# xLSTM cell block on one core: x turned by VectorE from 32x32 squares moved by DMA, in place of TensorE transposes

### What is the reference?

```python
x = x + 0.5 * ffn(layernorm(x))          # P = x@U1; H = gelu(P@V1 + b1); Q = H@U2; Q@V2 + b2
x = x + mlstm(layernorm(x))
x = x + 0.5 * ffn(layernorm(x))

def mlstm(x):                            # 8 heads, key width 32, value width 64
    q, k, v, o = x@Wq.T, x@Wk.T, x@Wv.T, x@Wog.T
    i, f = 15*tanh((x@Wi.T+bi)/15), 15*tanh((x@Wf.T+bf)/15)
    # per token t:
    m_new = max(f_t + m, i_t)
    C = exp(f_t+m-m_new) * C + exp(i_t-m_new) * outer(k_t, v_t)
    n = exp(f_t+m-m_new) * n + exp(i_t-m_new) * k_t
    h_t = (q_t/sqrt(32) @ C) / (max(abs(q_t/sqrt(32) @ n), exp(-m_new)) + 1e-6)
    return (sigmoid(o) * (layernorm(h)*ln_w + ln_b)) @ Wout.T
```

### Which lines change?

From step 3 on, x is turned in the cell as it is in the feed-forward phases. x is loaded four steps ahead, its statistics and normalisation are computed three steps ahead (statistics before the second `normalise`, normalisation before the second residual), SyncE then moves its squares with 16 DMAs into `moved`, and one step later VectorE transposes within squares back into the x buffer. `xt_hi` and `xt_lo` are made from that buffer, at the same places of the step as before, from SBUF in place of PSUM. `moved` takes the room of the separate residual buffer, so the residual is loaded into `y_out` itself, after the store of the step before has landed. Tokens of steps 0 to 2 are still turned on TensorE.

```diff
@@ -620,7 +620,13 @@
         d_wide = sb("d_wide", [P, H, TOK])
         d_scratch = nc.dram_tensor("cell_d_scratch", [H, TOK], F32, kind="Internal").ap()
         x_ln = this.x[:, :, :].rearrange("p (u c) d -> p u c d", u=2)
-        x_res, y_out = weights["out_buffer"][:, 0:2], weights["out_buffer"][:, 2:4]
+        y_out, moved = weights["out_buffer"][:, 0:2], weights["out_buffer"][:, 2:4]
+        SQ = 32
+        squares = moved.rearrange("p j (k a i) -> p (j k) a i", a=P // SQ, i=SQ)
+        by_k = moved.rearrange("p j (k t) -> p k j t", k=KD)
+        squares_of = [x_ln[:, u].rearrange("p j (k a i) -> p (j k) a i", a=P // SQ, i=SQ) for u in range(2)]
+        xf = [x_ln[:, u].rearrange("p j d -> p (j d)").rearrange("p (k t) -> p k t", k=KD) for u in range(2)]
+        MOVES = 16 * (P // SQ) ** 2
         xt_hi, xt_lo = sb("xt_hi", [P, KD, TOK], F32R), sb("xt_lo", [P, KD, TOK], F32R)
         stats, mv, veps, rstd = sb("stats", [P, 2, 6]), sb("mv", [P, 2, 2]), sb("veps", [P, 2]), sb("rstd", [P, 2])
         q_s = sb("q_s", [P, G, TOK])
@@ -664,7 +670,7 @@
             e_done wt_done s_done a_done n_done new_done new_copied den_step h_done c_done keep_c_done keep_c_turned bd_done
             h_stats_raw h_stats_done h_veps_done h_rstd_done h_scaled_done ho_done
             hot_mm hot_hi_done hot_lo_done y_mm y_done res_loaded
-            q_written k_written q_stacked k_stacked"""
+            q_written k_written q_stacked k_stacked squares_moved"""
         S = {k: sem(k) for k in names.split()}
         ln_loaded = [sem("ln_loaded0"), sem("ln_loaded1")]
         CHAIN = 12
@@ -682,13 +688,13 @@
 
 
             front(At(0, 0))
-            step(At(0, 0), True, True)
+            step(At(0, 0), True, True, True, True)
             with eng.Fori(0, NS // 2 - 2) as pair:
                 for u in (1, 2):
-                    step(At(pair, u), True, True)
-            step(At(0, NS - 3), True, True)
-            step(At(0, NS - 2), True, False)
-            step(At(0, NS - 1), False, False)
+                    step(At(pair, u), True, True, True, False)
+            step(At(0, NS - 3), True, True, False, False)
+            step(At(0, NS - 2), True, False, False, False)
+            step(At(0, NS - 1), False, False, False, False)
 
         @block.sync
         def _(sp):
@@ -699,7 +705,7 @@
                 sp.dma_start(x_ln[:, n.parity], part(n, src)).then_inc(ln_loaded[n.parity], 16)
 
             def load_res(n):
-                sp.dma_start(x_res[:, :, :], part(n, src)).then_inc(S["res_loaded"], 16)
+                sp.dma_start(y_out[:, :, :], part(n, src)).then_inc(S["res_loaded"], 16)
 
             def write_parts(n, split, parts, scratch, written):
 
@@ -732,18 +738,29 @@
                 sp.dma_start(d_wide[:, :, :].rearrange("p h t -> p (h t)"), d_scratch.rearrange("h t -> (h t)").partition_broadcast(P))\
                     .then_inc(S["d_wide_loaded"], 16)
 
-            def step(n, res, ln):
+            def move_squares(n):
+
+                sp.wait_ge(S["xn_done"], n.count(2, 2))
+                for a in range(P // SQ):
+                    for b in range(P // SQ):
+                        sp.dma_start(squares[b * SQ:(b + 1) * SQ, :, a], squares_of[n.parity][a * SQ:(a + 1) * SQ, :, b])\
+                            .then_inc(S["squares_moved"], 16)
+
+            def step(n, res, ln, third):
                 if res:
                     write_both(n + 1)
                     spread_d(n + 1)
                     sp.wait_ge(S["s_done"], n.count(4, 4))
                     read_both(n + 1)
                 if ln:
-                    sp.wait_ge(S["turned"], (n + 1).count(2, 2))
-                    load_ln(n + 3)
+                    sp.wait_ge(S["xt_lo_done"], (n + 2).count(2, 2))
+                    load_ln(n + 4)
                 sp.wait_ge(S["y_done"], n.count(2, 2))
                 sp.dma_start(part(n, dst), y_out[:, :, :]).then_inc(stored, 16)
+                if third:
+                    move_squares(n + 3)
                 if res:
+                    sp.wait_ge(stored, n.count(16, 16))
                     load_res(n + 1)
 
             sp.wait_ge(*stored_before)
@@ -753,15 +770,17 @@
             write_both(At(0, 0))
             spread_d(At(0, 0))
             read_both(At(0, 0))
+            sp.wait_ge(S["turned"], 4)
+            load_ln(At(0, 3))
             with sp.Fori(0, NS // 2 - 2) as pair:
                 for u in range(2):
-                    step(At(pair, u), True, True)
+                    step(At(pair, u), True, True, True)
             for n in range(NS - 4, NS):
                 if n == NS - 2:
-                    sp.wait_ge(S["turned"], 2 * NS)
+                    sp.wait_ge(S["xt_lo_done"], 2 * NS)
                     sp.wait_ge(stored, 16 * (NS - 2))
                     following.load(sp, next_view)
-                step(At(0, n), n + 1 < NS, n + 3 < NS)
+                step(At(0, n), n + 1 < NS, n + 4 < NS, n + 3 < NS)
 
         @block.gpsimd
         def _(pool):
@@ -813,11 +832,13 @@
                 out_gate(n, 0, first=True)
                 out_gate(n, 1, first=True)
 
-            def step(n, ahead, ln_ahead):
-                if ln_ahead:
+            def step(n, ahead, ln_ahead, third, first):
+                if first:
                     x_rstd(n + 2)
                 spread(n, 0)
                 h_rstd_of(n, 0)
+                if third:
+                    x_rstd(n + 3)
                 if not ahead:
                     following.deviation(nc, pool)
                 h_rstd_of(n, 1)
@@ -836,6 +857,13 @@
                 for b in range(2):
                     act.wait_ge(S["turned"], n.count(2, b + 1))
                     nc.scalar.activation(xt_hi[:, 2 * b:2 * b + 2], xt_bank[b][:, :], ACT.Copy).then_inc(S["xt_hi_done"], 1)
+
+            def turn_from_squares(n):
+                act.wait_ge(S["og_mm"], n.count(2))
+                for b in range(2):
+                    act.wait_ge(S["turned"], n.count(2, b + 1))
+                    nc.scalar.activation(xt_hi[:, 2 * b:2 * b + 2], xf[n.parity][:, 2 * b:2 * b + 2], ACT.Copy)\
+                        .then_inc(S["xt_hi_done"], 1)
 
             def gate_low(n):
                 act.wait_ge(S["gates_done"], n.count(1, 1))
@@ -959,8 +987,10 @@
                 else:
                     for i in NEXT_PARTS[6:]:
                         staging.high(act, i)
-                if ln_ahead:
+                if first:
                     turn(n + 2)
+                elif ln_ahead:
+                    turn_from_squares(n + 2)
                 if ahead:
                     og_evac(n + 1, 1)
                     og_finish(n + 1, 1)
@@ -995,6 +1025,19 @@
                     dve.wait_ge(S["xt_hi_done"], n.count(2, b + 1))
                     ks = slice(2 * b, 2 * b + 2)
                     nc.vector.tensor_tensor(xt_lo[:, ks], xt_bank[b][:, :], as_f32(xt_hi[:, ks]), ALU.subtract)\
+                        .then_inc(S["xt_lo_done"], 1)
+
+            def turn_squares(n):
+                dve.wait_ge(S["squares_moved"], (n + -3).count(MOVES, MOVES))
+                for b in range(2):
+                    ks = slice(2 * b, 2 * b + 2)
+                    nc.vector.transpose(xf[n.parity][:, ks].rearrange("p k (j t) -> p k j t", j=2), by_k[:, ks]).then_inc(S["turned"], 1)
+
+            def turn_from_squares(n):
+                for b in range(2):
+                    dve.wait_ge(S["xt_hi_done"], n.count(2, b + 1))
+                    ks = slice(2 * b, 2 * b + 2)
+                    nc.vector.tensor_tensor(xt_lo[:, ks], xf[n.parity][:, ks], as_f32(xt_hi[:, ks]), ALU.subtract)\
                         .then_inc(S["xt_lo_done"], 1)
 
             def gate_add(n):
@@ -1144,9 +1187,8 @@
             def residual(n, c):
                 if c == 0:
                     dve.wait_ge(S["res_loaded"], n.count(16, 16))
-                    dve.wait_ge(stored, n.count(16))
                 dve.wait_ge(S["y_mm"], n.count(2, c + 1))
-                nc.vector.tensor_tensor(y_out[:, c], wb[c][:, :], x_res[:, c], ALU.add).then_inc(S["y_done"], 1)
+                nc.vector.tensor_tensor(y_out[:, c], wb[c][:, :], y_out[:, c], ALU.add).then_inc(S["y_done"], 1)
 
             def first_norm(n):
                 for j in range(2):
@@ -1179,17 +1221,19 @@
                     return
                 exponents(n, 1)
                 attend(n, 0, 0)
-                if ln_ahead:
+                if first:
                     x_stats(n + 2)
                 q_low(n + 1)
                 attend(n, 0, 1)
-                if ln_ahead:
+                if first:
                     x_moments(n + 2)
                 k_low(n + 1)
                 gate_chain(n + 1)
                 attend(n, 1, 0)
-                if ln_ahead:
+                if first:
                     x_norm(n + 2)
+                elif ln_ahead:
+                    turn_squares(n + 2)
                 normalise(n, 0)
                 cols_evac(n + 1)
```

(10 more changed lines are left out.)

### What does the profiler show before the change?

How to read it: one execution, slowest core, us unless ns; L and a number is a source line. 1 busy time by engine, 2 the same in 40 slices (tenths; PEclk the granted TensorE clock), 3 DMA queues, 4 the chain that set the end, 5 groups by cost and what they waited for, 6 DMA issues and landing times. The chain is left out here.

```text
span 2035.0 us, 36748 instructions
## 1 busy us (share of the span) xinstructions
PE 1980.6 (97%) x11520; PEld 1681.7 (83%) x11520; DVE 1678.0 (82%) x3301; ACT 1229.3 (60%) x2444; POOL 585.2 (29%) x655
## 2 busy tenths in 40 slices
PE   6999999997999999999999999999997999999998
PEld 4788888886988888888988888888885777777777
DVE  7888888875888888888888888888887888888875
ACT  5878888784544444453544444444543877778776
POOL 3212222201242424242433434242423221222210
PEclk9999999999999999999999999999997999999999
DMA  4544444444555565656464655656563244444431
GB/s 165 119 104 122 115 115 122 103 112 142 160 168 179 151 186 155 183 159 178 151 176 153 172 169 156 185 153 184 157 188 112 83 104 104 116 113 121 103 83 63
DMA packets 339136, 284.00 MB, mean 140 GB/s; under 512 B 246960, under 2 KB 255680, under 8 KB 327184
## 3 DMA queue, kind: packets, MB, share of 16 engines
q1 hardware_dynamic: 333584, 273.55, 47.7%
q10 hardware_dynamic: 5328, 9.52, 1.5%
q0 software_dynamic: 176, 0.34, 0.0%
HBM read 169.83 MB, written 84.15 MB: 125 GB/s over the span
## 5 line engine op out<-in xcount | busy, mean ns | idle before, releaser
L455 DVE TENSOR_TENSOR ffn_h_lo<-ffn_hb,ffn_h_hi 128x512 fp32r<-128x512 f32 x512 | 351.1, 686 | 87.8 <-ACT ffn_h_hi L360 76.1
L356 ACT ACTIVATE ffn_hb<-ffn_hb,w_b 128x512 f32<-128x512 f32 x512 | 336.7, 658 | 70.1 <-PE ffn_hb L496 60.5
L360 ACT ACTIVATE ffn_h_hi<-ffn_hb 128x512 fp32r<-128x512 f32 x512 | 307.0, 600 | 16.2
L897 ACT ACTIVATE cell_wt<-cell_wt,cell_cols 128x128 f32<-128x128 f32 x512 | 159.5, 392 | 27.3 <-DVE cell_wt L1070 27.3
L301 POOL TENSOR_TENSOR ffn_veps<-ffn_mv,ln_eps 128x4 f32<-128x4 f32 x30 | 6.1, 204 | 581.7 <-DVE ffn_mv L385 581.7
L802 POOL TENSOR_TENSOR cell_state_bd<-cell_state,w_head_mask 128x260 f32<-128x260 f32 x126 | 76.8, 631 | 294.3 <-DVE cell_state L1109 261.8
L1264 PE MATMUL cell_wb<-vo_hi,cell_xt_hi 128*128 128x512 f32 x384 | 158.0, 412 | 0.8 <-ACT cell_og L877 0.7
L1266 PE MATMUL cell_wb<-vo_lo,cell_xt_hi 128*128 128x512 f32 x384 | 150.9, 393 | 0.0
L1265 PE MATMUL cell_wb<-vo_hi,cell_xt_lo 128*128 128x512 f32 x384 | 150.0, 391 | 0.0
L1264 PE MATMUL cell_wb<-cell_xt_hi,qk_hi 128*128 128x256 f32 x512 | 143.0, 279 | 0.0
L1266 PE MATMUL cell_wb<-cell_xt_lo,qk_hi 128*128 128x256 f32 x512 | 142.7, 279 | 0.0
(11 more groups left out here) (198 smaller groups left out, 5860.9 us busy)
## 6 DMA issues: line engine op xcount, KB each, us to landing
cell_d_wide<-cell_d_scratch SPq DMA_DIRECT2D x32, 1024.0 KB, 5.3
ffn_moved<-ffn_xn SPq DMA_DIRECT2D x448, 64.0 KB, 2.3
cell_k_stack<-cell_k_scratch SPq DMA_DIRECT2D x96, 256.0 KB, 6.0
cell_q_stack<-cell_q_scratch SPq DMA_DIRECT2D x96, 256.0 KB, 8.2
x_after_ffn<-out_buffer SPq DMA_DIRECT2D x16, 1024.0 KB, 3.8
x_first<-x_after_ffn SPq DMA_DIRECT2D x32, 512.0 KB, 9.2
out_buffer<-x_after_ffn SPq DMA_DIRECT2D x32, 512.0 KB, 4.1
cell_q_scratch<-cell_q_parts SPq DMA_DIRECT2D x32, 512.0 KB, 2.8
```

The source lines that it names most:

```text
L356: nc.scalar.activation(bank[:, :], bank[:, :], ACT.Gelu_apprx_tanh, bias=b1[:, j:j + 1]).then_inc(gelu_done, 1)
L360: nc.scalar.activation(h_hi[:, j % RING], bank[:, :], ACT.Copy).then_inc(h_hi_done, 1)
L455: nc.vector.tensor_tensor(h_lo[:, j % RING], h_bank[j % RING][:, :], as_f32(h_hi[:, j % RING]), ALU.subtract)\
L897: last = nc.scalar.activation(wt[:, g, j, c], wt[:, g, j, c], ACT.Exp, bias=cols[:, n.parity, c, r:r + 1])
```

### How fast was the old version?

| What | Value |
|---|---|
| median of three runs | 2035.34 us (2033.99 to 2035.82) |
| the profiled execution, its own time | 2036.78 us |
| its span | 2035.0 us |
| PE / DVE / ACT / POOL busy over the span | 97% / 82% / 60% / 29% |
| from 1100 to 1200 us (inside the cell phase): PE, DVE, ACT, POOL busy | 100.00, 85.75, 46.04, 36.61 us |
| the same stretch: granted TensorE clock, DMA share | 1.00, 0.56 |
| from 800 to 1500 us: executions of the once-per-step q rounding | 21 |
| VectorE idle in that stretch before the products of scores and weights, the final scaling, the residual, the denominator | 11.5, 21.7, 25.3, 12.5 us |

### What was expected?

The prediction took TensorE as the bound in the cell phase. From 2035 us it took off 25 for the transposes and added 8 for VectorE and 4 for SyncE: 2022 us, range 2010 to 2042 us.

### Did it help?

The edit cost 8.9% of the run time.

| What | Before | After |
|---|---|---|
| median | 2035.58 us (2033.99 to 2035.89, 4 runs) | 2217.65 us (2201.32 to 2232.75, 4 runs) |
| ratio to before | | 1.0895, 95% interval 1.0814 to 1.0975 |
| span of the profiled execution | 2035.0 us | 2210.2 us |
| from 900 to 1500 us: PE / DVE busy, granted clock | 600.00 / 517.01 us, 1.00 | 537.07 / 464.23 us, 0.98 |
| first and last store of the cell phase | 545.8 and 1564.5 us | 548.8 and 1739.6 us |

A forecast was written before the change was run, and what follows sets the result against it.

The forecast's parts named there:

- TensorE is the bound and loses 0.85 us of transposes per step, 25 us in all.: Cell phase: removing eight transposes of x from TensorE in 29 steps saves 25 us at most, all on the path.
- VectorE's added work costs 0.2 to 0.3 us per step.: Cell phase: two more transposes and a heavier second half-step on VectorE return as TensorE waits, 6 to 9 us in all.
- SyncE's moves delay the stacked reads by up to 3 us, 0.1 to 0.2 us of stall, 5 us in all (4 in the sum).: Cell phase: 16 moves behind the store hold SyncE's list 10 us, delaying stacked reads; some 5 us of stall in all.
- The hope that half the bytes would make an issue cheaper: SyncE's moves: each carries half the bytes of those measured, so only 0.1 to 0.2 us of stall per step was taken.
- No cost for the clock.: Cell phase: TensorE was read as busy at full clock from 1100 to 1200 us; the sum has no clock term.
- The strongest way to the other side: Cell phase: SyncE's moves make every first score wait over 1 us, with VectorE's later work on top; about 2043 us.

### Why was the prediction wrong?

The prediction was 2022 us, a gain of 13 us, with 2042 us as upper end; the kernel took 2217.65 us. The main cause is the place of the 16 moves in SyncE's ordered list. They hold it for 10.5 us ahead of the writes of q, k and decays, so the stacked q comes after TensorE wants it. With one plain copy in place of the 16 moves, which leaves the squares unmoved, and all else as changed, the kernel took 2098.9 us, 119 us less; the kernel before with 16 such moves added, and the residual in place, took 2261.1 us, where the residual in place alone took 2039.5.

- *TensorE is the bound and loses 0.85 us of transposes per step, 25 us in all.* That it was the bound was right. The size was wrong: the transposes filled a wait for ScalarE's tanh on a shared PSUM bank. Taking them out shortened that place by 0.45 us, from 1.29 to 0.84 us.
- *VectorE's added work costs 0.2 to 0.3 us per step.* Mis-sized. In the changed kernel TensorE waited 1.6 us per step (28.1 us in 18 steps) for low parts that VectorE makes, 1.2 of them for the head output's, which now stands behind the added statistics. With one copy in place of the moves and VectorE's order the same, that wait was 0.4 us, so part of it, too, came with the moves. In that run TensorE waited 1.8 us per step in all (31.2 us in 17 steps), nearly all for VectorE, and the time was 64 us over before. The prediction counted busy time and left out where in the order the work stands and what runs beside it. The second shows only with the list short: there the normalisation, next to GpSimd's products, took 1514 in place of 540 ns, twice, right before the residual that TensorE waits for, while in the changed kernel it took 587 ns.
- *SyncE's moves delay the stacked reads by up to 3 us, 0.1 to 0.2 us of stall, 5 us in all (4 in the sum).* This is the step that failed most. The price of an issue was right (0.63 us assumed, 10.5 us measured for 16), but the last read of the stacked q was issued 7.0 us later after the store, and TensorE waited 2.1 us for it in each step. The moves used up the list's waits for VectorE and 4.4 us more until the decays' write. The other 2.6 us were not foreseen: the three writes leave in one burst, and the read of the decays, which waits for the last of them to land, starts 4.2 us after that write in place of 1.3. VectorE, too, waited 1.2 us in each step for the last squares to land, which the prediction did not count. The hope that half the bytes would make an issue cheaper had no row behind it: 611 ns against the 629 of the feed-forward phases.
- *No cost for the clock.* It was not in the sum at all. Behind waits of 2 us the granted clock fell to 0.50 for about 3 us in 8 of 18 steps. An estimate: slow products and short gaps were some 2 us per step, as TensorE was busy 34.4 us of each (537.07 of 600 us, times 38.4), though it had 0.85 us less to do than in the 33.0 us before.
- *The strongest way to the other side, moves that delay the stacked reads so much that every first score waits,* was the right mechanism, at 2043 us. It priced the stall at a little over 1 us per step; measured were 2.1 us for the stacked q, 1.2 for the head output's low part, and the slow products. With the moves added to the kernel before, VectorE's order untouched, the wait for the stacked q was 4.7 us.

The residual in place was no large part (2039.5 us alone), nor were the small packets: 4 DMAs with the same 4096 packets took 2098.7 us. With all of the change's work kept, but the moves behind the stacked reads and the normalisation in the first half of the step, the kernel took 2072.7 us. So the place in the order accounts for most of the loss. Of the 38 us that were left over before, 14 came from the first step, where the moves stood ahead of the first store; but even from there on a step took 33.5 us against 32.9, so the change had no gain in it. What is left are waits for VectorE's low part of x and for GpSimd and ScalarE, and the gaps around them cost more than the 0.45 us saved. What an order without the late first store, or moves issued by another engine, would give was not tried.

### What carries over to other kernels?

An engine that only issues DMAs is an ordered list with a length of its own. Before adding to it, write down when each entry is issued, what it waits for and who needs what stands behind it: the slack is the list's waiting time ahead of the first critical entry, and entries that lose their spacing also queue behind each other. Before counting an instruction off the critical engine as saved, look at what that engine would wait for in its place. And work moved on VectorE has to be priced beside what GpSimd does at the new place.

### What did the runs show of the hardware that was not expected?

- An issue from SyncE costs by the DMA: 0.61 us for 256 packets of 128 B over 32 partitions, 0.75 us for 1024 over 128 partitions, 0.47 us for a plain copy of 512 KB.
- The small write of the decays took 0.30 us to issue when the two writes of 512 KB ahead of it had been issued over 3 us before, and 1.12 us right behind them (1.17 in the median of the changed kernel's 32).
- VectorE's normalisation of 128x512 from SBUF took 1514 ns in place of 540 beside GpSimd's tensor operations, in the run with one copy in place of the moves.
